# Silu's slope from ScalarE's derivative function, and the scaled identity of Newton-Schulz kept in PSUM

## The edit

In the gradient phase ScalarE now makes th = tanh(G/2) and sp = the derivative of silu at G. VectorE makes twice the silu as (th + 1) * G and reads G from PSUM for it; the two products that use it take a factor of 0.5 instead. `slope_1` and `slope_2` are gone, from GpSimd too, and the factor of 0.5 in `grad_gate` is gone. The gate product of the next tile waits for VectorE's `twice_swish` where it waited for ScalarE. No table load is put between tanh and the derivative function. In the Newton-Schulz phase the scaled identity is copied into a PSUM bank at the start, and `factor` reads it there.

```diff
--- before.py
+++ after.py
@@ -378,11 +378,11 @@
         self.ident, self.ones = sb("ident", [P, P]), sb("ones", [P, P])
         self.stats, self.moments = sb("stats", [P, NT, 6]), sb("moments", [P, NT, 2])
         self.guarded, self.rstd = sb("guarded", [P, NT]), sb("rstd", [P, NT])
-        names = ("FG FU sw th s1 s2 h w1 HT hTh hTl E dT dTh dTl D dh dl B du dg duh dul dgh dgl hh hl "
+        names = ("FG FU sw th sp h w1 HT hTh hTl E dT dTh dTl D dh dl B du dg duh dul dgh dgl hh hl "
                  "A_proj A_val A_gate pTh projh pTl projl").split()
         self.g = {n: self.sem("g_" + n) for n in names}
         self.n = {n: self.sem("n_" + n) for n in
-                  "q_used q_made trace total root rate v f gvh proj".split()}
+                  "q_used q_made trace total root rate v f gvh proj eye".split()}
         for n in ("used", "made", "x"):
             self.n[n] = [self.sem(f"n_{n}{m}") for m in range(3)]
 
@@ -693,7 +693,7 @@
             scaled(KEYS)
             keep_vT(3)
             high(3)
-            act.preload_act_table(ACT.Silu)
+            act.preload_act_table(ACT.Derivative_silu)
 
         @block.tensor
         def _(pe):
@@ -844,13 +844,14 @@
     LAST_LAG = 6
 
 
-    POOL_SLOPES, POOL_LOWS = (1, NT // 2), NT - 2
+    POOL_LOWS = NT - 2
     base, pair_base = step * NT, step * (NT // PAIR)
     KEEP, HOLD = 6, 8
     with ExitStack() as c:
         sb = lambda n, s, d=F32: c.enter_context(nc.sbuf_tensor(f"g{step}_{n}", s, d))
         ps = lambda n, s: c.enter_context(nc.psum_tensor(f"g{step}_{n}", s, F32))
         th, h, sw = k.work[:, 0:2, :], k.work[:, 2:4, :], k.work[:, 4:4 + KEEP, :]
+        sp = sb("sp", [P, 2, HID])
         du, dg, w1 = sb("du", [P, 2, HID]), sb("dg", [P, 2, HID]), sb("w1", [P, KEEP, HID])
         hh, hl = sb("hh", [P, HOLD, HID], F32R), sb("hl", [P, HOLD, HID], F32R)
         duh, dul, dgh, dgl = (sb(n, [P, 2, HID], F32R) for n in ("duh", "dul", "dgh", "dgl"))
@@ -915,10 +916,6 @@
                     pool.wait_ge(g["B"], base + PAIR * (p - 1))
                 low(p, dTl[:, p % 2, :], dT[:, p % 2, :], dTh[:, p % 2, :], g["dTl"])
 
-            def slope_2(t):
-                pool.wait_ge(g["s1"], base + t + 1)
-                pool.tensor_tensor(th[:, t % 2, :], sw[:, t % KEEP, :], th[:, t % 2, :], ALU.subtract).then_inc(g["s2"], 1)
-
             if step:
                 pool.wait_ge(g["pTh"], 1)
                 low(0, k.pTl[:, :], k.projT[:, :], k.pTh[:, :], g["pTl"])
@@ -928,7 +925,6 @@
             def in_slot(tile, pair):
                 tile(low_h, 3)
                 tile(low_dg, 6, 0, POOL_LOWS)
-                tile(slope_2, 1, *POOL_SLOPES)
                 pair(low_dT, 4)
                 tile(low_du, 6)
 
@@ -939,14 +935,14 @@
             def tanh(t):
                 act.wait_ge(g["FG"], base + t + 1)
                 if t > 1:
+                    act.wait_ge(g["sw"], base + t - 1)
+                act.activation(th[:, t % 2, :], psG[:, :], ACT.Tanh, scale=0.5).then_inc(g["th"], 1)
+
+            def slope(t):
+                act.wait_ge(g["FG"], base + t + 1)
+                if t > 1:
                     act.wait_ge(g["w1"], base + t - 1)
-                act.activation(th[:, t % 2, :], psG[:, :], ACT.Tanh, scale=0.5).then_inc(g["th"], 1)
-
-            def swish(t):
-                act.wait_ge(g["FG"], base + t + 1)
-                if t >= KEEP:
-                    act.wait_ge(g["du"], base + t - KEEP + 1)
-                act.activation(sw[:, t % KEEP, :], psG[:, :], ACT.Silu).then_inc(g["sw"], 1)
+                act.activation(sp[:, t % 2, :], psG[:, :], ACT.Derivative_silu).then_inc(g["sp"], 1)
 
             def high_du(t):
                 act.wait_ge(g["du"], base + t + 1)
@@ -996,13 +992,13 @@
 
             def in_slot(tile, pair):
                 tile(high_dg, 6)
-                tile(swish, 1)
                 pair(high_d, 5)
                 tile(high_du, 6)
                 tile(high_hT, 2)
                 pair(high_dT, 4)
                 tile(high_h, 2)
                 tile(tanh, 0)
+                tile(slope, 0)
 
             slots(in_slot)
             act.preload_act_table(ACT.Sqrt)
@@ -1027,7 +1023,6 @@
             def gate(t):
                 if t:
                     pe.wait_ge(g["sw"], base + t)
-                    pe.wait_ge(g["th"], base + t)
                 mm3(pe, psG[:, :], k.kTh[:, cols(t)], k.kTl[:, cols(t)], gvh[:, 0:HID], gvl[:, 0:HID]).then_inc(g["FG"], 1)
 
             def value(t):
@@ -1117,6 +1112,13 @@
 
         @block.vector
         def _(dve):
+            def twice_swish(t):
+                dve.wait_ge(g["th"], base + t + 1)
+                dve.wait_ge(g["sp"], base + t + 1)
+                if t >= KEEP:
+                    dve.wait_ge(g["du"], base + t - KEEP + 1)
+                dve.scalar_tensor_tensor(sw[:, t % KEEP, :], th[:, t % 2, :], 1.0, psG[:, :], ALU.add, ALU.mult).then_inc(g["sw"], 1)
+
             def hidden(t):
                 dve.wait_ge(g["sw"], base + t + 1)
                 dve.wait_ge(g["FU"], base + t + 1)
@@ -1124,22 +1126,14 @@
 
                     dve.wait_ge(g["HT"], base + t - 1)
                     dve.wait_ge(g["hl"], base + t - 1)
-                dve.tensor_tensor(h[:, t % 2, :], psU[:, :], sw[:, t % KEEP, :], ALU.mult).then_inc(g["h"], 1)
-
-
-            def slope_1(t):
-                dve.wait_ge(g["sw"], base + t + 1)
-                dve.wait_ge(g["th"], base + t + 1)
-                dve.scalar_tensor_tensor(th[:, t % 2, :], sw[:, t % KEEP, :], 1.0, th[:, t % 2, :], ALU.subtract, ALU.mult).then_inc(g["s1"], 1)
-
-            def slope_2(t):
-                dve.wait_ge(g["s1"], base + t + 1)
-                dve.tensor_tensor(th[:, t % 2, :], sw[:, t % KEEP, :], th[:, t % 2, :], ALU.subtract).then_inc(g["s2"], 1)
+                dve.scalar_tensor_tensor(h[:, t % 2, :], psU[:, :], 0.5, sw[:, t % KEEP, :], ALU.mult, ALU.mult).then_inc(g["h"], 1)
 
             def value_slope(t):
-                dve.wait_ge(g["s2"], base + t + 1)
+                dve.wait_ge(g["sp"], base + t + 1)
                 dve.wait_ge(g["FU"], base + t + 1)
-                dve.scalar_tensor_tensor(w1[:, t % KEEP, :], th[:, t % 2, :], 1.0, psU[:, :], ALU.add, ALU.mult).then_inc(g["w1"], 1)
+                if t >= KEEP:
+                    dve.wait_ge(g["dg"], base + t - KEEP + 1)
+                dve.tensor_tensor(w1[:, t % KEEP, :], psU[:, :], sp[:, t % 2, :], ALU.mult).then_inc(g["w1"], 1)
 
             def low_hT(t):
                 p = t // PAIR
@@ -1161,13 +1155,13 @@
                 dve.wait_ge(g["B"], base + t + 1)
                 if t > 1:
                     dve.wait_ge(g["dul"], base + t - 1)
-                dve.tensor_tensor(du[:, t % 2, :], psB[:, :], sw[:, t % KEEP, :], ALU.mult).then_inc(g["du"], 1)
+                dve.scalar_tensor_tensor(du[:, t % 2, :], psB[:, :], 0.5, sw[:, t % KEEP, :], ALU.mult, ALU.mult).then_inc(g["du"], 1)
 
             def grad_gate(t):
                 dve.wait_ge(g["B"], base + t + 1)
                 if t > 1:
                     dve.wait_ge(g["dgl"], base + t - 1)
-                dve.scalar_tensor_tensor(dg[:, t % 2, :], psB[:, :], 0.5, w1[:, t % KEEP, :], ALU.mult, ALU.mult).then_inc(g["dg"], 1)
+                dve.tensor_tensor(dg[:, t % 2, :], psB[:, :], w1[:, t % KEEP, :], ALU.mult).then_inc(g["dg"], 1)
 
             def low_dg(t):
                 dve.wait_ge(g["dgh"], base + t + 1)
@@ -1177,7 +1171,7 @@
                 dve.tensor_tensor(dgl[:, t % 2, :], dg[:, t % 2, :], dgh[:, t % 2, :].bitcast(F32), ALU.subtract).then_inc(g["dgl"], 1)
 
             def in_slot(tile, pair):
-                tile(slope_1, 1)
+                tile(twice_swish, 1)
                 pair(take_error, 4)
                 pair(low_d, 5)
                 tile(low_hT, 2)
@@ -1185,8 +1179,6 @@
                 tile(grad_gate, 5)
                 tile(hidden, 1)
                 tile(grad_value, 5)
-                tile(slope_2, 1, 0, POOL_SLOPES[0])
-                tile(slope_2, 1, POOL_SLOPES[1], NT)
                 tile(value_slope, 1)
 
             slots(in_slot)
@@ -1228,6 +1220,7 @@
         rate = sb("rate", [P, 3])
         small = [c.enter_context(nc.psum_tensor(f"n{step}_small{m}", [P, 4, P], F32)) for m in range(3)]
         side = c.enter_context(nc.psum_tensor(f"n{step}_side", [P, 4, P], F32))
+        eye = c.enter_context(nc.psum_tensor(f"n{step}_eye", [P, 4, P], F32))
         block = c.enter_context(nc.Block())
 
         def low(e, m):
@@ -1305,7 +1298,7 @@
                 if r_:
                     take_q(r_)
             take_q(K - 1)
-            act.preload_act_table(ACT.Silu)
+            act.preload_act_table(ACT.Derivative_silu if again else ACT.Silu)
             for m in range(2):
                 act.wait_ge(used[m], in_sbuf("new"))
                 half = slice(m * HID, (m + 1) * HID)
@@ -1316,7 +1309,7 @@
             def factor(name):
                 for m in ORDER:
```

(4 more changed lines are left out.)

## The program it belongs to

```python
def _newton_schulz(G, iters=5):
    a, b, c = (3.4445, -4.775, 2.0315)
    X = G / (jnp.linalg.norm(G) + 1e-07)
    ...
    for _ in range(iters):
        A = X @ X.T
        X = a * X + (b * A + c * (A @ A)) @ X
    ...
def loss_fn(p):
    h = jax.nn.swish(k_ttt @ p['gate']) * (k_ttt @ p['val'])
    pred = h @ p['proj']
    return jnp.mean((pred - v_ttt) ** 2)
for _ in range(TTT_STEPS):
    grads = jax.grad(loss_fn)(theta)
    theta = {kk: _muon_update(theta[kk], grads[kk]) for kk in theta}
```

## Where the time went without the edit

| | before |
|---|---|
| time, median of 3 runs | 411.45 us |
| time of the profiled execution | 409.7 us |
| its span, slowest core | 408.0 us (cores 400.6 to 408.0) |
| TensorE busy | 353.4 us (87%) |
| VectorE busy | 299.5 us (73%) |
| ScalarE busy | 227.5 us (56%) |
| GpSimd busy | 232.6 us (57%) |
| `slope_1`, L1133, VectorE, 128x512 | 32 times, mean 1064 ns |
| `slope_2`, L920, GpSimd, 128x512 | 14 times, mean 1292 ns |
| `slope_2`, L1137, VectorE, 128x512, between 50 and 265 us | 17 times seen, mean 1131 ns |
| `value_slope`, L1142, VectorE, 128x512 | 32 times, mean 684 ns |
| `grad_gate`, L1170, VectorE, 128x512 | 32 times, mean 679 ns |
| silu, L949, ScalarE, 128x512, between 50 and 265 us | 30 times seen, mean 590 ns |
| tanh, L943, ScalarE, 128x512 | 32 times, mean 598 ns |
| `factor`, L1319, VectorE, 128x128 | 30 times, median 292 ns, mean 551 ns, longest 4519 ns |
| `poly`, L1325, VectorE, 128x128 | 30 times, median 282 ns, longest 293 ns |

### One profiled run, no edit

One profiled execution on the slowest core, in us unless ns is written; L12 is line 12 of the kernel. 1 busy time (PEld: TensorE's weight loads), 2 busy tenths in 40 slices (PEclk: granted clock), 3 DMA queues, 4 the chain that ended last, 5 costly groups with the idle time before them and its releaser, 6 DMA issues. The chain is left out here.

```text
span 408.0 us, 6479 instructions; the slowest of 8 cores (400.6 to 408.0 us)
## 1 busy us (share of the span) xinstructions
PE 353.4 (87%) x2012; PEld 279.0 (68%) x2012; DVE 299.5 (73%) x666; ACT 227.5 (56%) x515; POOL 232.6 (57%) x225
## 2 busy tenths in 40 slices
PE   0887699999999997699999999866698968999975
PEld 0564468878888885478878888766496645777764
DVE  4957599899996555799899996566347656778635
ACT  1467677666665655677656665633331346777612
POOL 2233289998889301589998889274263431433502
PEclk9999899999999999999999999986878689999986
DMA  6100000000000000000000000082000000000000
GB/s 163 37 0 2 1 0 2 1 2 0 2 0 0 2 2 0 1 2 1 2 1 2 1 1 2 7 235 76 0 2 1 0 0 2 1 2 2 2 2 13
DMA packets 6982, 5.81 MB, mean 14 GB/s; under 512 B 1058, under 2 KB 6435, under 8 KB 6820
## 3 DMA queue, kind: packets, MB, share of 16 engines
q1 hardware_dynamic: 6948, 5.39, 4.9%
HBM read 5.26 MB, written 0.13 MB: 13 GB/s over the span
## 5 line engine op out<-in xcount | busy, mean ns | idle before, releaser
L892 POOL TENSOR_TENSOR g_hl<-work,g_hh 128x512 fp32r<-128x512 f32 x32 | 47.7, 1491 | 0.0
L892 POOL TENSOR_TENSOR g_dgl<-g_dg,g_dgh 128x512 fp32r<-128x512 f32 x28 | 43.4, 1550 | 0.0
L892 POOL TENSOR_TENSOR g_dul<-g_du,g_duh 128x512 fp32r<-128x512 f32 x32 | 42.3, 1325 | 1.6 <-ACT g_duh L955 1.6
L1133 DVE SCALAR_TENSOR_TENSOR work<-work 128x512 f32<-128x512 f32 x32 | 34.0, 1064 | 9.3 <-ACT work L949 8.6
L943 ACT ACTIVATE work<-g_G 128x512 f32<-128x512 f32 x32 | 19.1, 598 | 36.3 <-PE g_G L64 36.3
L1636 POOL TENSOR_SCALAR t_pr<-t_pr,t_rinv 128x512 f32<-128x512 f32 (+1 forms) x32 | 18.3, 585 | 31.3 <-DVE t_rinv L1814 31.2
L961 ACT ACTIVATE g_dgh<-g_dg 128x512 fp32r<-128x512 f32 x32 | 20.0, 626 | 13.0 <-DVE g_dg L1170 13.0
L1319 DVE SCALAR_TENSOR_TENSOR n_F<-A,aI 128x128 f32<-128x128 f32 x30 | 15.3, 551 | 16.0 <-ACT A L1295 12.0
L920 POOL TENSOR_TENSOR work<-work 128x512 f32<-128x512 f32 x14 | 18.1, 1292 | 15.4 <-DVE work L1133 15.4
L1170 DVE SCALAR_TENSOR_TENSOR g_dg<-g_B,g_w 128x512 f32<-128x512 f32 x32 | 21.7, 679 | 3.9 <-PE g_B L64 3.9
L1142 DVE SCALAR_TENSOR_TENSOR g_w<-work,g_U 128x512 f32<-128x512 f32 x32 | 21.9, 684 | 2.9 <-POOL work L920 2.2
(11 more groups left out here) (335 smaller groups left out, 1167.4 us busy)
## 6 DMA issues: line engine op xcount, KB each, us to landing
raw_wqkv<-in_w_qkv SPq DMA_DIRECT2D x1, 1536.0 KB, 11.7
x<-in_x SPq DMA_DIRECT2D x4, 256.0 KB, 4.0
raw_we<-in_We SPq DMA_DIRECT2D x1, 512.0 KB, 4.5
wout<-in_w_out SPq DMA_DIRECT2D x1, 512.0 KB, 9.2
mask<-in_mask SPq DMA_DIRECT2D x1, 384.0 KB, 8.3
gv<-in_ttt_gate SPq DMA_DIRECT2D x1, 256.0 KB, 4.6
gv<-in_ttt_val SPq DMA_DIRECT2D x1, 256.0 KB, 6.7
proj<-in_ttt_proj SPq DMA_DIRECT2D x1, 256.0 KB, 6.9
```

What stands on the lines that cost most here:

```text
L892: pool.tensor_tensor(dst, src, high.bitcast(F32), ALU.subtract).then_inc(made, 1)
L1133: dve.scalar_tensor_tensor(th[:, t % 2, :], sw[:, t % KEEP, :], 1.0, th[:, t % 2, :], ALU.subtract, ALU.mult).then_inc(g["s1"], 1)
```

## On the chip

The edit saved 2.9% of the run time.

The kernel after takes 398.68 us, the median of 4 runs (397.94 to 402.6), against 411.6 us before (411.27 to 411.85, 4 runs). The ratio is 0.9706, with a 95% interval of 0.9642 to 0.977. The kernel is faster by 12.9 us.

What follows compares the result with a forecast made beforehand. The prediction took TensorE to set the gradient phases' pace and the factor, held beside GpSimd, to delay the second Newton-Schulz phase: 411.45 - 10.2 - 1.0 + 0.6 = 400.8 us, range 397.5 to 405.

Steps and rivals of the forecast that it cites:

- one term: Both gradient phases: VectorE's lost work is mostly off the path, worth 0.5 us in each, 1 us in all.
- the main mechanism: Second Newton-Schulz phase: the factor, no longer held beside GpSimd once the identity lies in PSUM, saves 10.2 us.
- Its size: Second Newton-Schulz phase: 28.32 us against 18.14 us in the first; the 10.2 us hold 8.0 us of stalls and slower TensorE.
- The copy: Both Newton-Schulz phases: copying the identity into PSUM adds about 0.3 us in each, 0.6 in all.
- The way to a slower kernel: Gradient phases: next gate product waits for tanh, derivative and VectorE; 0.6 us per tile adds 19 us, 420 us; slower 0.04.
- GpSimd's splitting would end before the shortened phase: Second Newton-Schulz phase: GpSimd's own work ends at 280.5 us, before the shortened phase would.

## Afterwards

### Why the prediction was right, and where one term was off

The prediction was 400.8 us, and 398.68 us was measured; the direction, the range and the main mechanism were right, and one term of the sum was too small. That the sum came within 2.1 us is in part luck, as errors of both signs met in it: by stage medians the gradient phases gave 2.6 us more than was said, the second Newton-Schulz phase gave 0.8 us less, and the rest of the kernel gave 0.8 us back.

**The main cause.** VectorE's factor F = b*A + a*I had both inputs in SBUF, and in the second Newton-Schulz phase it was held while GpSimd split the later weights in SBUF: groups of three took up to 5.15 us where 0.74 us is normal. With the identity in PSUM no group takes more than 0.74 us, though GpSimd does the same work, and the phase falls from 28.6 to 19.4 us (medians of the 8 cores). With the identity in PSUM as the only change the kernel took 403.71 us against 410.83. With GpSimd's splitting delayed instead and the factor left in SBUF, the phase took 19.1 us, though the loads kept the DMA engines busy for 0.95 of a stretch of 5 us in it. One run takes the hold away from the side of the operand, the other from the side of GpSimd, so it is the two engines' work in SBUF and not the loads. The Trainium skill states such a rule in the page "SBUF — State Buffer", sections "SBUF: two separate sides" and "Who interferes with whom": a VectorE operation with two SBUF inputs and a GpSimd operation that reads SBUF exclude one another, and whichever comes second waits for the first to finish. The trace of the kernel before agrees in the main. These are GpSimd's operations beside the held factors on its slowest core, and the factors over the whole kernel (minimum, median and maximum in ns):

```profile
267.94 2.35 POOL L490 TENSOR_TENSOR weh<-raw_we,ones 128x1024 fp32r<-128x1024 f32 x1 [3.17 <-DMA raw_we<-in_We]
270.37 2.48 POOL L494 TENSOR_TENSOR wel<-raw_we,weh 128x1024 fp32r<-128x1024 f32 x1
...
275.72 2.45 POOL L494 TENSOR_TENSOR bel<-raw_be,beh 1x1024 fp32r<-1x1024 f32 x1
278.14 2.33 POOL L490 TENSOR_TENSOR wh<-raw_wqkv,ones 128x1024 fp32r<-128x1024 f32 x1
...
L1319 DVE SCALAR_TENSOR_TENSOR n_F<-A,aI x30: 278/292/4519, 143.3 to 284.4; 128x128 f32<-128x128 f32 x30
```

Two factors of the group that started at 268.74 us were held, one until 270.45 and one until 273.00 us, each 0.15 us past the end of a GpSimd operation (270.29 and 272.85). In one point the measurement differs from the rule, and the measurement decides: a single factor that started at 276.10 us ended only at 280.62, after 4.52 us, longer than any one of GpSimd's operations, so it waited through two of them in a row. On the other seven cores none was held for more than 2.50 us.

**Its size.** The prediction took 10.2 us from the difference between the second and the first phase on the slowest core, less 0.3 us for the copy. On that core's number in the trace after (19.4 us with the copy, from 29.3) it is 9.9 us, as predicted. Over the 8 cores the median is 9.1 us, because on some cores the holds were shorter (25.8 us for the phase before). The 10.2 us hold more than the held factors (8.0 us on that core). TensorE also stood still during the holds (1.93 us busy of the 5 us from 270 us on), and the granted clock before fell to 0.50 of 2.4 GHz, that is 1.2 GHz, between 282 and 286 us (length, busy us and instructions of PE, PEld, DVE, ACT, POOL, then clock, DMA share, GB/s):

```profile
282.00:286.00 4.00, 4.00 (x21) 4.00 (x21) 1.12 (x4) 2.19 (x9) 0.00 (x0) 0.50 0.00 0
```

Between 270 and 290 us it was 0.74 to 0.91 on the 8 cores before; in the kernel after it was 1.00 on all of them between 262 and 279 us. A wait was removed, and the low clock that followed it went too.

**The copy.** It was put at 0.3 us a phase. It took 0.29 us, and the first Newton-Schulz phase went from 19.15 to 19.45 us. Right.

**The gradient phases: the step that was off.** The prediction read TensorE as busy for 73.15 us of 74 and concluded that VectorE's lost work was mostly off the path, worth 0.5 us a phase. It was worth 1.5 and 2.1 us, 3.6 us in all, where 1.0 was said; with the factor's identity left in SBUF and only the slope changed, the two phases took 98.1 and 99.5 us, as in the kernel after. A busy share near 1 was no proof that TensorE set the pace. In the same 70 us at the same clock it ran 367 matmuls before and 378 after, with 69.3 and 70.0 us busy. The hold is at work here too: before, the first slope step (both inputs in SBUF) took 1064 ns and the second on VectorE 1131 ns, and two of GpSimd's three groups of low parts took 1540 and 1570 ns in the mean instead of 1292 and 1296 after. The slope steps stood ahead of `value_slope`, whose end frees the bank that TensorE's value product needs. In two runs the kernel after was given one more VectorE operation a tile at that place, 128x512, whose result nobody reads. With both inputs in SBUF it took 1169 ns and made the two phases 6.3 us longer; with one input in PSUM it took 680 ns and made them 1.5 us longer. So about three quarters of what such an operation costs is the hold. How the 3.6 us divide among the hold, the lighter queues of VectorE and GpSimd and the new order of the stages was not shown, since no run took one of them away alone. The Trainium skill names this case too, in the section "Who interferes with whom" of the page "SBUF — State Buffer": the rule depends on two SBUF inputs. The trace agrees, as the twin with one input in PSUM wasn't held here (at most 685 ns on any core).

**The way to a slower kernel.** The next gate product now waits for tanh, the derivative and VectorE one after another, and a loss of 0.6 us in each of the 32 tiles was put as the rival, for 420 us. It didn't cost anything in the steady part: between 60 and 130 us the trace after shows on the slowest core 0.6 us of waits of TensorE's matmuls and weight loads, none of them for the gate product's bank. These are all of them:

```profile
PE g_H L1039 <- DVE work L1129: 0.4, 1, 0.4
...
PEld g_E L62 <- DVE g_hTl L1141: 0.2, 1, 0.2
```

(engine, tile and line, who released it: us in total, times, longest.) VectorE, on the other hand, waited 5.0 us there for ScalarE before the operation that makes twice the silu; it had the room. In the filling of the pipeline, earlier, the gate product did wait for that operation (1.7 us of matmul waits between 36 and 60 us on that core); the phase as a whole was still shorter by 1.5 us.

**What was given back.** The rest of the kernel took 0.8 us more (medians). The prediction said that GpSimd's splitting would end before the shortened phase. That held on five cores. On three it ended at 279.8 to 282.0 us, held up GpSimd's own low part of the weights, and the next phase began 1.1 us later after VectorE's end (2.5 instead of 1.4 us). The clock moved too: between 296 and 331 us before, and between 284 and 319 us after, 35 us each behind the phase, the median of the 8 cores fell from 0.84 (0.79 to 0.90) to 0.79 (0.79 to 0.85). How much of the 0.8 us is the clock wasn't isolated.

### What to carry to other kernels

Where VectorE and GpSimd work side by side, look for VectorE operations whose mean lies far above their median and whose inputs are both in SBUF. Moving one input, even a constant, to a free PSUM bank removed the hold here for the price of one copy of 0.29 us a phase. Don't take a busy share of 99% as proof that an engine sets the pace: count its instructions in a fixed window, look at the waits of its weight loads, and see whether the operations that free its banks are stretched. And once a hold is gone, check whose chain ends the stage next; here it was GpSimd's on three of eight cores.

### What was not expected of the hardware

A hold shows neither as idle time nor with a releaser: the wait is inside the operation's duration (5.15 us for three factors that take 0.74). One more 128x512 operation a tile, added to the gradient phases of the kernel after with one input in PSUM, never went above 682 ns, from a minimum of 677, in 30 operations on the slowest core beside a working GpSimd, while its twin with both inputs in SBUF ranged from 675 to 1733 ns. The twin in SBUF:

```profile
L1142 DVE SCALAR_TENSOR_TENSOR g_spare<-work,g_w x30: 675/752/1733, 53.7 to 246.8; 128x512 f32<-128x512 f32 x30
```

And the one with an input in PSUM:

```profile
L1142 DVE SCALAR_TENSOR_TENSOR g_spare<-g_U,g_w x30: 677/679/682, 53.5 to 241.9; 128x512 f32<-128x512 f32 x30
```

(minimum, median and maximum in ns.) Tanh and the derivative function ran in turn on ScalarE, 64 times in all, with medians of 599 and 592 ns, and between 60 and 130 us ScalarE was never idle before the derivative (0.0 us in 12), so changing from one to the other cost nothing that shows.
